# The last group tile by tile, two node layers moved forward on PE, the flag read before the last step, SP waiting for the stores

**Trace summary.** One profiled execution on the slowest core, in us unless ns is written; L12 is line 12 of the kernel. 1 busy time (PEld: TensorE's weight loads), 2 busy tenths in 40 slices (PEclk: granted clock), 3 DMA queues, 4 the chain that ended last, 5 costly groups with the idle time before them and its releaser, 6 DMA issues. The chain is left out here.

```text
span 584.9 us, 10576 instructions
## 1 busy us (share of the span) xinstructions
PE 435.0 (74%) x2990; PEld 404.8 (69%) x2990; DVE 358.9 (61%) x815; ACT 162.0 (28%) x426; POOL 432.3 (74%) x424
## 2 busy tenths in 40 slices
PE   5898786777766786886786678777677697677673
PEld 5887776676766785876675578767667586677572
DVE  3698566665665666657656656666566566665632
ACT  0334232332232232222223222233232323223220
POOL 6777777777777777777777777777777777777730
PEclk9999789978888978787888996888997978798865
DMA  7622222222222222222222222222222222222210
GB/s 233 154 71 62 64 69 63 68 63 62 68 62 61 68 63 68 66 59 72 59 63 70 60 60 71 63 68 63 63 68 63 63 68 63 62 67 64 60 31 10
DMA packets 33128, 40.24 MB, mean 69 GB/s; under 512 B 15881, under 2 KB 22618, under 8 KB 33114
## 3 DMA queue, kind: packets, MB, share of 16 engines
q0 software_dynamic: 13312, 27.29, 19.5%
q1 hardware_dynamic: 15680, 10.46, 6.0%
q10 hardware_dynamic: 4122, 2.31, 1.4%
HBM read 36.77 MB, written 3.25 MB: 68 GB/s over the span
## 5 line engine op out<-in xcount | busy, mean ns | idle before, releaser
L268 POOL DMA_INDIRECT xg<-table_src,idx x400 | 414.9, 1037 | 121.9 <-issue 121.6
L400 PE MATMUL ps_m<-oh,h_sb 128*128 128x96 f32 x832 | 130.7, 307 | 130.0 <-DVE acc L727 129.5
L400 PEld LDWEIGHTS ps_m<-oh,h_sb 128*128 128x128 f32 x832 | 115.3, 215 | 149.3 <-issue 103.9
L712 DVE TENSOR_TENSOR h_pre<-ps_h,xg 128x512 f32<-128x512 f32 x100 | 69.1, 691 | 176.4 <-DMA xg<-table_src,idx 173.3
L388 PE MATMUL ps_h<-rhs,lhs 128*128 128x128 f32 x832 | 139.2, 319 | 1.5 <-ACT xgt L551 1.1
L388 PEld LDWEIGHTS ps_h<-rhs,lhs 128*128 128x128 f32 x832 | 126.3, 231 | 2.6 <-issue 1.7
L545 ACT ACTIVATE lhs<-ps_t 96x512 f32<-96x512 f32 x104 | 61.4, 590 | 219.9 <-PE ps_t L364 219.8
L697 DVE TENSOR_REDUCE ohsum<-oh 128x96 f32<-128x384 f32 x104 | 85.5, 822 | 3.6
L715 DVE SCALAR_TENSOR_TENSOR h_sb<-h_pre 128x512 f32<-128x512 f32 x104 | 71.9, 692 | 5.5
L364 PE MATMUL ps_t<-ident,oh 128*96 128x128 f32 x416 | 72.7, 305 | 0.0
L692 DVE TENSOR_TENSOR oh<-iota_f,rel 128x384 f32<-128x384 f32 x104 | 57.1, 549 | 0.0
(11 more groups left out here) (102 smaller groups left out, 336.6 us busy)
## 6 DMA issues: line engine op xcount, KB each, us to landing
lhs<-in_eT SPq DMA_DIRECT2D x52, 128.0 KB, 2.8
xg<-table_src,idx POOLq DMA_INDIRECT x400
table_src<-tab SPq DMA_DIRECT2D x6, 256.0 KB
out_rows<-y_sb ACTq DMA_DIRECT2D x25, 60.0 KB
xt_sb<-in_xT SPq DMA_DIRECT2D x2, 512.0 KB, 8.1
idx<-in_srcT SPq DMA_DIRECT2D x52, 4.0 KB
xt_sb<-in_xT SPq DMA_DIRECT2D x1, 525.5 KB, 5.1
w_sb<-in_weights ACTq DMA_DIRECT2D x1, 448.0 KB, 7.2
```

The source lines that it names most:

```text
L268: pool.indirect_dma_start(out=xg[:, g, j * P:(j + 1) * P], out_offset=None, in_=table[:, :], in_offset=bass.IndirectOffsetOnAxis(ap=idx[:, ...
L400: mm = pe.matmul(ps_m[:, 0:WIN], h_sb[:, g % 2, j * P:(j + 1) * P], oh[:, g, j, :], start=(j == 0), stop=(j == TILES - 1))
L712: dve.tensor_tensor(h_pre[:, :], ps_h[:, g % 2, :], xg[:, g, :], ALU.add).then_inc(pre_added, 1)
```

**Starting point.**

- three measured executions: 584.89, 586.51, 586.90 us (median 586.51)
- profiled execution, its span: 584.9 us (no time of its own is given beside the span)
- granted TensorE clock, mean: 0.863
- busy: PE, DVE, ACT, POOL: 74%, 61%, 28%, 74%
- last gather ends on GpSimd: 561.61 us
- last store is issued: 576.95 us

**Reference program.**

```python
e_in    = e_feat @ We + be + (x[src] @ Ws + bs) + (x[dst] @ Wd + bd)
e_emb   = lrelu(e_in @ T1 + tb1) @ T2 + tb2              # slope 0.2
message = segment_sum(e_emb, dst, num_segments=3125)
h   = x @ Wpd + bpd + (message @ Wpe + bpe)
h   = lrelu(h) @ P1 + pb1
h   = lrelu(h) @ P2 + pb2
out = lrelu(h) @ P3 + pb3
return layernorm(x + out)                                # per node
```

**Change tried.**

- On PE, in the last step, layer 3 of the slab before comes before the segment matmuls of group 2. The last group's segment matmuls, the 90-node layers and the 62-node layers come in another order.
- The last group is handled tile by tile: each tile's gather has a semaphore of its own, and VectorE adds and activates 128 columns at a time. For the 62 nodes, PE adds the node term and the degree term to the sum before the messages' term.
- VectorE does `statistics` of the slab before ahead of the hand-on of the last slab.
- The flag is computed after step 1; PE, ACT and DVE read it in front of the last step. SP, in place of ACT, waits for the stores. GpSimd's last step is written out.

```diff
@@ -246,6 +248,8 @@
                 general_group(0)
                 with sp.Fori(1, NG) as n:
                     general_group(n)
+            sp.wait_ge(y_out[0], 16 * STEPS)
+            sp.wait_ge(y_out[1], 16)
...
-            with pool.Fori(PEEL, STEPS) as i:
+            with pool.Fori(PEEL, STEPS - 1) as i:
                 for g in range(GROUPS):
                     gather(i, g, table_src)
+            for g in range(GROUPS - 1):
+                gather(STEPS - 1, g, table_src)
+            gather(STEPS - 1, GROUPS - 1, table_src, end_gathered)
...
+            def end_seg(j):
+                g = GROUPS - 1
+                pe.wait_ge(acc_added, NG - 1)
+                pe.wait_ge(end_h, j + 1)
+                mm = pe.matmul(ps_m[:, 0:WIN], h_sb[:, g % 2, j * P:(j + 1) * P], oh[:, g, j, :],
+                               start=(j == 0), stop=(j == TILES - 1))
+                if j == TILES - 1:
+                    mm.then_inc(seg_done, 1)
+            def end_nodes():
+                o = ps_t[:, WINDOWS, 0:TAIL]
+                pe.wait_ge(xslab_ready[1], 1)
+                pe.matmul(o, W("Wpd"), xslab[:, 1, 0:TAIL], start=True, stop=False)
+                pe.wait_ge(end_deg, 1)
+                pe.matmul(o, deg_w[:, :], acc[:, 1, END:END + TAIL], start=False, stop=False)
+            def end_sums():
+                pe.wait_ge(acc_added, NG)
+                pe.matmul(ps_t[:, WINDOWS, 0:TAIL], w_msg[:, :], acc[:, 0, END:END + TAIL],
+                          start=False, stop=True).then_inc(layer_mm[1], 1)
...
@@ -455,11 +481,13 @@
                         pre(i, g)
                     if g >= 2 and k >= 1:
                         layer(i - 1, 2 * (g - 2))
+                    if last and g == GROUPS - 1:
+                        layer(i - 1, 3)
                     if g >= 1:
                         seg(i, g - 1)
                     elif k >= 1:
                         seg(i - 1, GROUPS - 1)
-                    if g >= 2 and k >= 1:
+                    if g >= 2 and k >= 1 and not (last and g == GROUPS - 1):
...
-            pe.wait_ge(bad_done, 1)
-            pe.matmul(ps_t[0:1, TURNED, 0:1], badsum[:, :], ones[:, 0:1], start=True, stop=True).then_inc(flag_mm, 1)
+                if i == 1:
+                    pe.wait_ge(bad_done, 1)
+                    pe.matmul(ps_t[0:1, TURNED, 0:1], badsum[:, :], ones[:, 0:1],
+                              start=True, stop=True).then_inc(flag_mm, 1)
             with pe.Fori(PEEL, STEPS - 1) as i:
                 step(i, PEEL)
-            step(STEPS - 1, PEEL, True)
-
-            layer(STEPS - 1, 0, END)
-            seg(STEPS - 1, GROUPS - 1)
-            for k in range(1, 4):
-                layer(STEPS - 1, k, END)
-                layer(0, k - 1, TAIL, 1)
-            layer(0, 3, TAIL, 1)
-
             pe.wait_ge(flag_done, 1)
             wrong = pe.value_load(flag[0:1, 0:1], min_val=0, max_val=NG * GROUP)
+            step(STEPS - 1, PEEL, True)
+            layer(STEPS - 1, 0, END)
+            end_seg(0)
+            end_seg(1)
+            end_nodes()
+            layer(STEPS - 1, 1, END)
+            end_seg(2)
+            end_seg(3)
+            layer(STEPS - 1, 2, END)
+            end_sums()
+            layer(0, 1, TAIL, 1)
+            layer(STEPS - 1, 3, END)
+            layer(0, 2, TAIL, 1)
+            layer(0, 3, TAIL, 1)
...
+            act.wait_ge(flag_done, 1)
+            wrong = act.value_load(flag[0:1, 0:1], min_val=0, max_val=NG * GROUP)
             step(STEPS - 1, PEEL, True)
+            copy_xslab(0, LAST, TAIL, 1)
             copy_xslab(STEPS - 1, (STEPS - 1) * SLAB, END)
-            copy_xslab(0, LAST, TAIL, 1)
             deviation(STEPS - 2)
             layer_out(STEPS - 1, 0, END)
+            layer_out(STEPS - 1, 1, END)
             store(STEPS - 2, (STEPS - 2) * SLAB)
-            layer_out(STEPS - 1, 1, END)
             layer_out(STEPS - 1, 2, END)
             deviation(STEPS - 1, END)
             store(STEPS - 1, (STEPS - 1) * SLAB, END)
             deviation(0, TAIL, 1)
             store(0, LAST, TAIL, 1)
-            act.wait_ge(y_out[0], 16 * STEPS)
-            act.wait_ge(y_out[1], 16)
-
-            act.wait_ge(flag_done, 1)
-            wrong = act.value_load(flag[0:1, 0:1], min_val=0, max_val=NG * GROUP)
             with act.If(wrong > 0):
+                act.wait_ge(y_out[0], 16 * STEPS)
+                act.wait_ge(y_out[1], 16)
...
+            def end_hidden(j):
+                g = GROUPS - 1
+                c = slice(j * P, (j + 1) * P)
+                dve.wait_ge(pre_done, NG)
+                dve.wait_ge(end_gathered[j], 16)
+                if j == 0:
+                    dve.wait_ge(h_ready, NG - 1)
+                dve.tensor_tensor(h_pre[:, c], ps_h[:, g % 2, c], xg[:, g, c], ALU.add).then_inc(end_added, 1)
+                if j == 0:
+                    dve.wait_ge(seg_done, NG - 2)
+                dve.wait_ge(end_added, j + 1)
+                dve.scalar_tensor_tensor(out=h_sb[:, g % 2, c], in0=h_pre[:, c], scalar=SLOPE, in1=h_pre[:, c],
+                                         op0=ALU.mult, op1=ALU.max).then_inc(end_h, 1)
+            def end_degrees():
+                g = GROUPS - 1
+                o = g * SHIFT
+                dve.wait_ge(ohsum_ready, NG)
+                dve.wait_ge(acc_added, NG - 1)
+                dve.tensor_tensor(acc[:, 1, o:o + WIN], acc[:, 1, o:o + WIN], ohsum[:, g, :], ALU.add).then_inc(end_deg, 1)
+            def end_messages():
+                o = (GROUPS - 1) * SHIFT
+                dve.wait_ge(seg_done, NG)
+                dve.tensor_tensor(acc[:, 0, o:o + WIN], acc[:, 0, o:o + WIN], ps_m[:, 0:WIN], ALU.add).then_inc(acc_added, 1)
+            def copy_flag():
+                dve.wait_ge(flag_mm, 1)
+                dve.tensor_copy(flag[:, :], ps_t[0:1, TURNED, 0:1]).then_inc(flag_done, 1)
...
+            copy_flag()
             with dve.Fori(PEEL, STEPS - 1) as i:
                 step(i, PEEL)
+            dve.wait_ge(flag_done, 1)
+            wrong = dve.value_load(flag[0:1, 0:1], min_val=0, max_val=NG * GROUP)
             step(STEPS - 1, PEEL, True)
+            statistics(STEPS - 2)
+            end_hidden(0)
             add_sums(STEPS - 1, GROUPS - 2, STEPS - 1)
             hand_on(STEPS - 1, NG - 1, END)
-            statistics(STEPS - 2)
-            hidden(STEPS - 1, GROUPS - 1)
+            end_hidden(1)
+            end_degrees()
+            end_hidden(2)
             normalize(STEPS - 2)
-            add_sums(STEPS - 1, GROUPS - 1, STEPS - 1)
+            end_hidden(3)
+            end_messages()
             last_layer_out(0)
             last_layer_out(1)
             statistics(STEPS - 1, END)
             last_layer_out(2)
             normalize(STEPS - 1, END)
-            dve.wait_ge(flag_mm, 1)
-            dve.tensor_copy(flag[:, :], ps_t[0:1, TURNED, 0:1]).then_inc(flag_done, 1)
             statistics(0, TAIL, 1)
             normalize(0, TAIL, 1)
-            dve.wait_ge(flag_done, 1)
-            wrong = dve.value_load(flag[0:1, 0:1], min_val=0, max_val=NG * GROUP)
             with dve.If(wrong > 0):
```

More of the change, by code:

```diff
@@ L153, in gnn_resnorm @@
         slab_ready, last_added = sem("slab_ready"), sem("last_added")
+        end_gathered = [sem(f"end_gathered{j}") for j in range(TILES)]
+        end_added, end_h, end_deg = sem("end_added"), sem("end_h"), sem("end_deg")
         xslab_ready, layer_mm, layer_act, stats_done, var_done, sd_done, rstd_done, y_ready, y_out = (
@@ L254, in _, with gather @@
             pool.reg_mov(nothing, 0)
-            def gather(i, g, table):
+            def gather(i, g, table, landed=None):
                 n = i * GROUPS + g
@@ L270, in gather @@
                         in_offset=bass.IndirectOffsetOnAxis(ap=idx[:, g // 2, col:col + 1], axis=0),
-                        bounds_check=bound, oob_is_err=True).then_inc(gathered[g], 16)
+                        bounds_check=bound, oob_is_err=True).then_inc(landed[j] if landed else gathered[g], 16)
             pool.memset(ident[:, :], 0.0).then_inc(ident_zero, 1)
@@ L411, in layer @@
                     pe.matmul(o, W("Wpd"), xslab[:, lane, 0:width], start=True, stop=False)
[L412 to L418, removed]
+                    pe.wait_ge(slab_ready, s + 1)
+                    sums = slab[:, :, 0:width]
                     pe.matmul(o, deg_w[:, :], sums[:, 1, :], start=False, stop=False)
@@ L470, in _ @@
                 step(i, i)
-            pe.wait_ge(bad_done, 1)
-            pe.matmul(ps_t[0:1, TURNED, 0:1], badsum[:, :], ones[:, 0:1], start=True, stop=True).then_inc(flag_mm, 1)
+                if i == 1:
+                    pe.wait_ge(bad_done, 1)
+                    pe.matmul(ps_t[0:1, TURNED, 0:1], badsum[:, :], ones[:, 0:1],
+                              start=True, stop=True).then_inc(flag_mm, 1)
             with pe.Fori(PEEL, STEPS - 1) as i:
                 step(i, PEEL)
+            pe.wait_ge(flag_done, 1)
```

(9 more changed lines are left out.)

**Effect.** Change in run time: -1.2%.

The changed kernel took 577.81 us (median of 4, 576.00 to 582.51), the kernel before 586.44 us (median of 4). The ratio is 0.9876, 95% interval [0.9831, 0.9921]: 7.3 us less, 4.6 to 9.9 us by the interval. The two medians lie 8.6 us apart; with four executions of each, one of which took 582.51 us, the two measures differ by that much. The profiled execution took 577.5 us with a span of 575.5 us, so 2.0 us of the measured time lie outside the span.

A forecast was written before the change was run, and what follows sets the result against it. GpSimd's gathers, one every 1.31 us, were taken to pace the steady loop, unchanged; gains come after the last gather. 586.5 - 2.3 (hand-on, quarters) - 2.5 (end) + 0.3 (early reads) = 582.0 us, range 579.5 to 585.2.

The forecast's parts named there:

- the 7.9 us: From 577.00 to 584.90, when no engine computes: last store, ScalarE's wait, flag read, branch and end; 2.5 us estimated won.
- The early hand-on of the last slab: After the last gather: with layer 3 moved forward, VectorE hands on near 562 instead of 563.14, about 1.1 us won.
- The last group in quarters: Last group's segment matmuls (1.79 us) mostly fill gaps between 90-node layers; 1.2 us won, final layer 573.0 rather than 575.31.
- both terms together: Early hand-on (1.1 us) plus last group in quarters (1.2 us), after the last gather: 2.3 us won.
- nearly full at its slow clock: TensorE in the last group: stays nearly full, so most segment matmuls are moved rather than removed; 1.2 us taken.
- The allowance of 0.3 us for the early reads: Earlier flag reads stall TensorE, ScalarE and VectorE once, mostly inside VectorE's waits for gathers; 0.3 us added.
- The other side: Written-out last gather step and flag reads stall paced engines some 6 us, end keeps 7.9 us: 590 us; slower given 0.04.

**Why the prediction was wrong.**

The forecast was 582.0 us with a range of 579.5 to 585.2; 577.81 us were measured, 1.7 us below the range. The direction was right. The gain was 7.3 us by the ratio (8.6 us by the medians) where 4.5 us were forecast. Two parts made it, each worth 3.7 us when run alone: the end of the kernel behind the last store, and the new order (layer 3 and the statistics of the slab before moved forward, the last group in quarters between the layers). In the two profiles of the change the end is the larger part: 5.0 us, against 3.3 us between the last gather and the last store.

**The main cause, the end.** The kernel before ended 7.95 us after its last store was issued because GpSimd's closing DRAIN, the instruction with which each engine's queue ends and which took 8.567 us there, stood behind its read of the flag, and VectorE wrote the flag only at 575.0 us of 584.9. With the flag computed early the DRAIN runs beside the last layers. The early flag alone, in the otherwise unchanged kernel, gave 582.47 us (ratio 0.9941 [0.9920, 0.9961], 3.5 us). With the early reads and SyncE's wait for the stores as well, and the old order kept, the ratio was 0.9936 [0.9903, 0.9969], 3.7 us, with an end 2.88 us behind the last store. Making GpSimd alone read late in the changed kernel brought the end back to 7.89 us and the ratio to 0.9940.

**The step that failed.** The prediction gave the 7.9 us to "ScalarE's wait for it, its read of the flag and its branch, and the end", and estimated 2.5 us from the earlier read and from moving the wait to SyncE. The trace showed 5.0 us. The estimate had no row behind it, and GpSimd was not in it. Moving the wait for the stores to SyncE alone brought ScalarE's closing DRAIN from 580.0 to 577.9 us and nothing to the time (0.9989 [0.9963, 1.0015]). The queues' own instructions in the trace of before, above all those that read the flag and those that close each queue, would have shown it without a run: four engines were done between 576.1 and 581.0, the fifth at 584.7. With 5.0 us in place of 2.5 us the sum gives 579.5 us, the lower end of the range; the 1.7 us below it are the other part's or the spread's.

**The early hand-on of the last slab, forecast at 1.1 us: about half of it.** The prediction had the vector engine hand on the last slab earlier because layer 3 of the slab before was moved forward. With that layer and the statistics moved forward alone the hand-on came 1.16 us after the last gather instead of 2.54 us. But the last group's rows landed only 2.7 us after their gather was issued, TensorE waited 2.15 us for VectorE, and the last store came 15.79 us after the last gather instead of 16.35 us: 0.56 us won in the trace, none seen in the time (0.9997 [0.9972, 1.0023]). The prediction did not look at the wait behind the one that it removed.

**The last group in quarters, forecast at 1.2 us: most of the gain of the new order.** The new order with the flag and the waits as before was 3.7 us faster (0.9937 [0.9911, 0.9962], so 2.2 to 5.2 us), against 2.3 us forecast for both terms together; by the times alone that the terms were too small is not settled. The traces show it: from the last gather to the last store 16.35 us before, and 11.7 to 13.0 us in three profiles of the new order. The prediction called TensorE "nearly full at its slow clock" and took that clock as given. In that stretch the granted clock was 0.50 to 0.62 in four of five profiles with the last group whole and 0.74 to 0.81 in all three of the new order. The unchanged order took 12.43 us there with the full clock throughout and 16.35 to 17.19 us with the low one, so the level of the clock is worth as much as the whole gain. That not all of the gain is clock is suggested by one profile of each order in which VectorE took up the last rows equally soon: the new order took 11.74 us at 0.74, the old one 12.43 us at 1.00. The shares were not separated. TensorE's longest wait in the last 20 us was 0.7 us in the new order and 1.8 to 2.1 us in the old, but one profile of the old order kept the full clock with a wait of 1.8 us; why the new order holds the clock longer is left open.

**The allowance of 0.3 us for the early reads: too small to be seen.** The reads took about 0.5 us on each engine at 536 to 539 us, and the last gather was issued at 559.5 us, against 560.6 us before. It lay anywhere between 558.2 and 560.6 us in the profiles of the old order, so 0.3 us would not show. The other side, 590 us from stalls of the written-out gathers and reads, did not come: GpSimd's pauses between its last, written-out gathers stayed at 0.30 us.

**The sum.** The two parts alone gave 3.7 us each, 7.4 us together, and the whole change 7.3 us by its ratio: they add up, as far as intervals of 1.5 to 2.6 us to either side can tell. The 9.4 us between the two profiled spans hold 1.08 us of an earlier last gather, which lies within the spread just named and is not put down to the change.

**What to carry to other kernels.**

Look at each engine's last instructions at the end of the span, queue instructions included, before giving the time behind the last store to anyone; here the engine that had nothing left to do set the end, for it had a fixed cost behind a late read. Let an engine with a long closing instruction finish early: compute what it still has to read as soon as its inputs exist. Leaving the wait for the stores to SyncE, which has nothing else to do, brought nothing while GpSimd set the end; what it brings once that is gone was not run by itself. A removed wait is worth no more than the distance to the next one behind it (here the landing of the last gather: 0.56 us of 1.38 us were left). And where the end of a kernel is short dependent matmuls, look at the granted clock there before judging an order by one profile: the same code took 12.43 us at one level and 16.35 us or more at the other.

**What was not expected of the hardware.**

GpSimd's closing DRAIN took 8.567 us in all five profiles in which GpSimd had been idle when it began (the kernel before, and those with SyncE waiting for the stores, GpSimd reading late, the new order alone, and layer 3 forward), and ended 8.57 to 8.6 us after the last gather in the three in which it was queued behind gathers. The closing DRAINs of the other four engines took 7 to 120 ns. The Trainium skill, in "VectorE: DVE Perf Modes", section "The DRAIN you can't avoid", gives the boilerplate DRAINs as about 12 ns on all five engines. The traces here agree roughly for SyncE (7 ns) and in five of eight profiles for ScalarE (8 ns, else 77 to 120 ns), less for VectorE and TensorE (66 to 73 ns) and not at all for GpSimd, and the measurement decides. Whether GpSimd's gathers are the reason was not tried.

Jumping over the general path, which these inputs never enter, costs time, too: TensorE's branch took 4.65 us before, 3.37 us after and 5.35 us with the flag early alone, and VectorE's DRAIN began 2.9, 3.0 and 3.9 us after its branch. In the changed kernel this, on VectorE, sets the end. ScalarE's branch took 0.05 us in the same three profiles. The Trainium skill, in "Runtime: NRT & Kernel Launch", section "Instruction fetch mechanics", says that a taken branch out of the loaded pages has to fetch its target by DMA first; the instruction queues did move one block in the profile before between 578 and 579 us, inside both of these stretches, but no run here isolates it.
